# Graph attention and expert layer: value weights in float32 strips, and weight loads in 4 KB rows

## The edit

Wv joins the matrices that are multiplied in float32 strips: its chunks come right after those of Wk (order Wq, Wk, Wv, then Wiq and Wik), its groups are evacuated with the bias like those of Wk, and the cast and the subtraction of its chunks, the split of x, the scaled copy and the transposes of the values are gone. Every chunk is loaded by two DMAs, each with rows of 4 KB. The first Wiv chunk (20) is now the one that is split in quarters. In split chunks TensorE does all products with the high part first and those with the low part after them. The small products of the edge keys come before chunk 2 instead of after it.

```diff
-NATURAL = (WV, WIV, W2)
+NATURAL = (WIV, W2)
...
-ORDER = [(WQ, 0), (WQ, 1), (WQ, 2), (WQ, 3), (WV, 0), (WK, 0), (WK, 1), (WK, 2), (WV, 1), (WK, 3)]
-ORDER += [(WIQ, 0), (WIQ, 1), (WV, 2), (WIK, 0), (WIK, 1), (WIQ, 2), (WV, 3), (WIQ, 3), (WIK, 2), (WIK, 3)]
+ORDER = [(m, i) for m in (WQ, WK, WV) for i in range(CPM)]
+ORDER += [(m, i) for pair in (0, 2) for m in (WIQ, WIK) for i in (pair, pair + 1)]
...
-GROUPS = [(WQ, i) for i in range(CPM)] + [(WK, 0), (WK, 1)]
+GROUPS = [(WQ, i) for i in range(CPM)] + [(WK, 0), (WK, 1), (WV, 0), (WV, 1)]
...
-EARLY = (4, 8, 12)
-
-HALVES = 4
+EARLY = (20,)
...
         def landed(engine, c):
-            engine.wait_ge(w_landed[c % RING], 16 * (c // RING + 1))
+            engine.wait_ge(w_landed[c % RING], 32 * (c // RING + 1))
...
-                if c == HALVES:
-                    sp.dma_start(ring[:, c % RING, 0:KG // 2], weights[c][:, 0:KG // 2]).then_inc(half_landed, 16)
-                    sp.dma_start(ring[:, c % RING, KG // 2:KG], weights[c][:, KG // 2:KG])\
-                        .then_inc(w_landed[c % RING], 16)
-                else:
-                    sp.dma_start(ring[:, c % RING], weights[c]).then_inc(w_landed[c % RING], 16)
+
+                for half in (slice(0, KG // 2), slice(KG // 2, KG)):
+                    sp.dma_start(ring[:, c % RING, half], weights[c][:, half]).then_inc(w_landed[c % RING], 16)
...
-            act.copy(x_hi[:, :, :], xc[:, :, :]).then_inc(x_hi_done, 1)
...
             def value_hi(i):
-                act.wait_ge(v_ready, i + 1)
+                act.wait_ge(evac, GROUPS.index((WV, i)) + 1)
...
-            early_split_hi(4)
-            early_split_hi(8)
-            act.wait_ge(rstd_n_ready, 1)
-            value_rows(0)
...
             value_hi(0)
-            early_split_hi(12)
-            split_hi(16)
-            value_rows(1)
-            split_hi(20)
+            value_hi(1)
+            early_split_hi(20)
             softmax_exp(0)
-            value_hi(1)
             softmax_exp(1)
...
-                    to, count = quad(k, i), KG
-                row = {WQ: 0, WK: 1, WIQ: 2, WIK: 3}[m]
+                    to, count = quad({WK: k, WV: v}[m], i), KG
+                row = {WQ: 0, WK: 1, WIQ: 2, WIK: 3, WV: 4}[m]
...
-            def value_tiles(i):
-                dve.wait_ge(vT_done, i + 1)
-                dve.tensor_tensor(quad(v, i), tiles(aux[3], KG), column(bias[:, 4, KG * i:KG * (i + 1)], KG), ALU.add)\
-                    .then_inc(v_ready, 1)
...
+                else:
+                    pe.wait_ge(hi_done, SPLIT.index(c) + 1)
+                    for i in range(KG):
+                        w_high(i)
+                    pe.wait_ge(lo_done, SPLIT.index(c) + 1)
+                    for i in range(KG - 1):
+                        w_low(i)
+                last = w_low(KG - 1)
                 last.then_inc(chunk_done, 1)
...
+            group_chunk(4, xn, ready_normed)
             group_chunk(5, xn, ready_normed)
-            group_chunk(6, xn, ready_normed)
-            group_chunk(7, xn)
+            for c in range(6, 10):
+                group_chunk(c, xn)
...
-            split_chunk(8, x_hi, x_lo, stat)
-            group_chunk(9, xn)
...
-            values_transposed(0)
-            pair_chunk(10, q)
-            pair_chunk(11, q)
+            group_chunk(10, xn)
+            group_chunk(11, xn)
+            pair_chunk(12, q)
```

More of the change, by code:

```diff
@@ L104, in gnn_ffn_kernel @@
         x1_sq = k2
-        x_hi, x_lo = h_hi, h_lo
         hid = q
@@ L186, in gnn_ffn_kernel @@
         w_landed = [sem(f"w_landed{i}") for i in range(RING)]
-        half_landed = sem("half_landed")
         row_i_ready = sem("row_i_ready")
@@ L212, in gnn_ffn_kernel @@
         early_lo = sem("early_lo")
[L213 to L217, removed]
         cells_out = sem("cells_out")
@@ L446, in early_split_hi @@
                     act.wait_ge(chunk_done, SPLIT[SPLIT.index(c) - PARTS] + 1)
[L447 to L450, removed]
+                landed(act, c)
                 for i in range(KG):
-                    if c == HALVES and i == KG // 2:
-                        landed(act, c)
                     act.copy(w_hi[:, parts_of(c), i], ring[:, c % RING, i])\
                         .then_inc(hi_done if i == KG - 1 else early_hi, 1)
-            def value_rows(h):
-                act.wait_ge(chunk_done, done_count(WV, h))
-                act.activation(cut(nat, h), stat[0:N, :], ACT.Copy, scale=rstd_n[:, 0:1]).then_inc(v_nat, 1)
             def value_hi(i):
-                act.wait_ge(v_ready, i + 1)
+                act.wait_ge(evac, GROUPS.index((WV, i)) + 1)
                 act.copy(quad(v_hi, i), quad(v, i)).then_inc(v_hi_done, 1)
@@ L687, in attention_sum @@
                     .then_inc(ao_ready, 1)
-            dve.wait_ge(x_hi_done, 1)
-            dve.tensor_tensor(x_lo[:, :, :], xc[:, :, :], x_hi[:, :, :].bitcast(F32), ALU.subtract).then_inc(x_lo_done, 1)
             dve.wait_ge(rstd_done, 1)
@@ L699, in _ @@
             edge_codes()
-            early_split_lo(4)
             evacuate(3)
@@ L704, in _ @@
             evacuate(4)
-            early_split_lo(8)
             dve.wait_ge(late_done, 1)
@@ L710, in _ @@
             evacuate(5)
-            value_tiles(0)
             evacuate(6)
             value_lo(0)
-            early_split_lo(12)
             evacuate(7)
+            value_lo(1)
             build_mask()
[L717 to L720, removed]
+            for g in range(8, 12):
+                evacuate(g)
+            evacuate(12)
             scores(0)
             scores(1)
[L723 to L727, removed]
+            evacuate(13)
+            early_split_lo(20)
+            evacuate(14)
             normalise(0)
-            evacuate(13)
+            evacuate(15)
             normalise(1)
@@ L903, in split_chunk, with w_high, w_low @@
                 m, kg, h = chunk_of(c)
-                if c not in EARLY:
-                    pe.wait_ge(lo_done, SPLIT.index(c) + 1)
                 out_ = to[0:N, first:end]
-                for i in range(KG):
-                    kt = KG * kg + i
+                def w_high(i):
+                    if c in EARLY:
+                        pe.wait_ge(*((hi_done, SPLIT.index(c) + 1) if i == KG - 1 else (early_hi, early_count(c, i))))
+                    kt, w = KG * kg + i, w_hi[:, parts_of(c), i, first:end]
+                    nc.tensor.matmul(out_, hi[:, kt], w, start=(m != W2 and kt == 0), stop=False)
+                    nc.tensor.matmul(out_, lo[:, kt], w, start=False, stop=False)
+                def w_low(i):
                     if c in EARLY:
                         pe.wait_ge(*((lo_done, SPLIT.index(c) + 1) if i == KG - 1 else (early_lo, early_count(c, i))))
[L911 to L914, removed]
+                    kt = KG * kg + i
+                    return nc.tensor.matmul(out_, hi[:, kt], w_lo[:, parts_of(c), i, first:end], start=False,
+                                            stop=(kt == KT - 1))
+                if c in EARLY:
+                    w_high(0)
+                    for i in range(1, KG):
+                        w_high(i)
+                        w_low(i - 1)
+                else:
+                    pe.wait_ge(hi_done, SPLIT.index(c) + 1)
+                    for i in range(KG):
+                        w_high(i)
+                    pe.wait_ge(lo_done, SPLIT.index(c) + 1)
+                    for i in range(KG - 1):
+                        w_low(i)
+                last = w_low(KG - 1)
                 last.then_inc(chunk_done, 1)
@@ L940, in _ @@
             strips(stat, 256, ones, rdiag[:, 0], True, True).then_inc(rstd_done, 1)
-            pair_chunk(2, xc)
             pe.wait_ge(key_w_ready, 1)
@@ L946, in _ @@
                                  start=True, stop=True).then_inc(keys_done, 1)
+            pair_chunk(2, xc)
             pair_chunk(3, xc)
-            pe.wait_ge(x_lo_done, 1)
-            pe.wait_ge(evac, 1)
-            split_chunk(4, x_hi, x_lo, stat)
             def ready_normed(kt):
@@ L954, in ready_normed @@
                     pe.wait_ge(xn_ready, kt // KG + 1)
+            group_chunk(4, xn, ready_normed)
             group_chunk(5, xn, ready_normed)
-            group_chunk(6, xn, ready_normed)
-            group_chunk(7, xn)
+            for c in range(6, 10):
+                group_chunk(c, xn)
             pe.wait_ge(late_landed, 32)
             nc.tensor.transpose(aux[3][:, 0:2 * KT], late_rows[:, :], ident[0:2 * KT, 0:2 * KT]).then_inc(late_done, 1)
-            split_chunk(8, x_hi, x_lo, stat)
-            group_chunk(9, xn)
[L964 to L969, removed]
-            pe.wait_ge(late_out, 1)
-            values_transposed(0)
-            pair_chunk(10, q)
-            pair_chunk(11, q)
+            group_chunk(10, xn)
+            group_chunk(11, xn)
+            pair_chunk(12, q)
+            pe.wait_ge(late_out, 1)
+            pe.wait_ge(src_ready, 1)
```

(11 more changed lines are left out.)

## The computation

```python
h = layernorm(x)
q = h @ wq.T + bq;  k = h @ wk.T + bk;  v = h @ wv.T + bv
q2 = heads(q @ wiq.T + biq); k2 = heads(k @ wik.T + bik); v2 = heads(v @ wiv.T + biv)
scores = q2 @ k2.T / 8 + mask(edges, edge types)      # 16 heads of 64
x = x + (softmax(scores) @ v2) @ wo.T + bo
f = layernorm(x)
gate = softmax over the top 2 of (f @ Wr + br)
x = x + sum_e gate[:, e] * (gelu(f @ W1[e] + b1[e]) @ W2[e] + b2[e])
```

## Where the time went without the edit

| what | value |
|---|---|
| time, median of 3 runs | 124.54 us (124.34 to 124.74) |
| the profiled execution's own time | 124.72 us |
| its span | 122.6 us |
| TensorE matmul busy | 117.6 us (96%) |
| TensorE weight load busy | 100.4 us (82%) |
| VectorE busy | 76.5 us (62%) |
| ScalarE busy | 50.2 us (41%) |
| HBM read | 38.34 MB, 316 GB/s over the span |
| chain that ended last | PE 70%, DMA 17%, DMA issue 5%, VectorE 3% |

### Profiler output for the unedited kernel

One profiled execution on the slowest core, in us unless ns is written; L12 is line 12 of the kernel. 1 busy time (PEld: TensorE's weight loads), 2 busy tenths in 40 slices (PEclk: granted clock), 3 DMA queues, 4 the chain that ended last, 5 costly groups with the idle time before them and its releaser, 6 DMA issues.

```text
span 122.6 us, 4247 instructions
## 1 busy us (share of the span) xinstructions
PE 117.6 (96%) x1898; PEld 100.4 (82%) x1898; DVE 76.5 (62%) x168; ACT 50.2 (41%) x94; POOL 15.7 (13%) x46
## 2 busy tenths in 40 slices
PE   5999998999999999999999999999999999999991
PEld 2489885898699979986998676789998899979690
DVE  5564849964812918461797999604974529599331
ACT  4082074004283500602799929269123224691000
POOL 7302059990000000000000000000000010000000
PEclk9999999999999999999999999999999999999999
DMA  4999999999999999999999999999999300000022
GB/s 119 414 390 420 333 418 419 428 419 417 420 417 407 420 419 422 425 422 414 414 414 422 417 422 323 411 422 419 414 419 403 128 5 5 0 0 0 5 61 68
DMA packets 6621, 39.00 MB, mean 318 GB/s; under 512 B 1254, under 2 KB 1718, under 8 KB 2124
## 3 DMA queue, kind: packets, MB, share of 16 engines
q1 hardware_dynamic: 6348, 38.59, 77.5%
q10 hardware_dynamic: 256, 0.15, 0.6%
HBM read 38.34 MB, written 0.39 MB: 316 GB/s over the span
## 4 chain that ended last, share of the span: by engine, by line
PE 70%; DMA 17%; SPq 5%; DVE 3%; ACT 1%; issue 1%; DVEq 0%
PE acc L851 33%; DMA ring<-weights 17%; PE stat L912 5%; PE stat L914 4%; PE stat L913 4%; PE acc L912 2%; PE aux L912 2%; SPq L353 2%; PE acc L914 2%; PE aux L914 2%; PE aux L913 2%; PE acc L913 2%; PE aux L851 2%; PE aux L979 1%; DVE part L761 1%; PE aux L1021 1%
## 5 line engine op out<-in xcount | busy, mean ns | idle before, releaser
L851 PE MATMUL acc<-k,ring 128*64 128x96 f32 x704 | 31.0, 247 | 0.0
L851 PEld LDWEIGHTS acc<-k,ring 128*64 128x64 f32 x704 | 29.5, 137 | 0.8 <-issue 0.4
L442 ACT CAST w_hi<-ring 128x2048 fp32r<-128x2048 f32 x9 | 16.8, 1899 | 14.1 <-DMA ring<-weights 14.1
L851 PE MATMUL acc<-q,ring 128*64 128x96 f32 x512 | 22.2, 247 | 0.0
L851 PEld LDWEIGHTS acc<-q,ring 128*64 128x64 f32 x512 | 21.3, 137 | 1.0 <-issue 0.8
L663 DVE TENSOR_TENSOR w_lo<-ring,w_hi 128x2048 fp32r<-128x2048 f32 x9 | 20.4, 2283 | 0.1
L417 POOL TENSOR_SCALAR hot<-scratch,ecol_f,code 128x96 bf16<-128x96 f32 x12 | 11.1, 935 | 6.1 <-DVE code L607 6.1
L851 PEld LDWEIGHTS acc<-xc,ring 128*64 128x64 f32 x256 | 10.8, 138 | 1.1 <-DMA ring<-weights 0.8
L851 PE MATMUL acc<-xc,ring 128*64 128x96 f32 x256 | 11.4, 248 | 0.0
L454 ACT CAST w_hi<-ring 128x512 fp32r<-128x512 f32 x12 | 6.5, 616 | 10.7 <-DMA ring<-weights 10.7
L670 DVE TENSOR_TENSOR w_lo<-ring,w_hi 128x512 fp32r<-128x512 f32 x12 | 7.6, 697 | 3.2 <-ACT w_hi L454 3.2
(11 more groups left out here) (190 smaller groups left out, 170.9 us busy)
## 6 DMA issues: line engine op xcount, KB each, us to landing
ring<-weights SPq DMA_DIRECT2D x35, 1024.0 KB, 19.1
ring<-weights SPq DMA_DIRECT2D x2, 512.0 KB, 12.1
x_sb<-xT SPq DMA_DIRECT2D x1, 240.0 KB, 3.0
out<-v2n_all SPq DMA_DIRECT2D x1, 192.0 KB, 2.1
out<-v2n_all SPq DMA_DIRECT2D x2, 96.0 KB, 1.7
x_sb<-xT ACTq DMA_DIRECT2D x1, 144.0 KB, 2.8
b_all<-b SPq DMA_DIRECT2D x6, 16.0 KB
cols_sb<-cols SPq DMA_DIRECT2D x1, 56.0 KB, 6.1
```

Source lines behind the costliest of these rows:

```text
L442: act.copy(w_hi[:, parts_of(c)], ring[:, c % RING]).then_inc(hi_done, 1)
L851: last = nc.tensor.matmul(to[j:j + STRIP, first:first + N], w[:, j:j + STRIP], rhs, start=start, stop=stop)
```

## Measured

Slower: a run takes 3.6% more time than it did.

The changed kernel takes 129.09 us (median of 4 executions, 128.42 to 130.16) against 124.64 us for the kernel before measured beside it: a ratio of 1.0363, 95% interval 1.0321 to 1.0405. It is slower, where 122.0 us was forecast. The profile is of the execution of 130.16 us.

What follows compares the result with a forecast made beforehand. TensorE was taken as the bound from about 33 us, with loads and splits setting the pace before. 124.54 us less 2.7 of removed TensorE time plus 0.2 lost to loads gave 122.0 us, range 120.8 to 124.6.

Steps and rivals of the forecast that it cites:

- stays the bound: From about 33 us TensorE bounds the stage and later stays the bound, so the 2.7 us gain should reach the end.
- a strip chunk at 2.69 us: Wv chunks: three float32 strip chunks take 8.07 us, 2.69 each, against 2.94 for a split chunk; four times 0.25 saved.
- The sizes of the removed work: On TensorE: 0.7 us of waits, 1.0 us of value transposes, 1.0 us from cheaper Wv chunks; 2.7 us in sum.
- the 2 us of transposes and cheaper chunks: Wv on TensorE: two sets of value transposes, 1.0 us, and four strip chunks replacing split ones, 1.0 us.
- TensorE's waits for the low parts of two Wv chunks: Before about 33 us TensorE waits twice for the low part of a Wv chunk; 0.7 us in all removed.
- 0.2 us lost to the loads: Up to about chunk 8, early chunks run at the pace of the transfers, which takes back 0.2 us.
- A dip to 279 GB/s: Loads while chunk 4 with 4 KB rows moved: 279 GB/s, taken as passing since a later stretch showed 430.
- The other side of the forecast: Smaller rows load slower: 0.7 us lost per chunk, 36 chunks at 3.2 us, 129 us in all; slower had chance 0.18.

## Review

### Why the prediction was wrong

The forecast was 122.0 us, faster than before; the kernel takes 129.09.

**The main cause.** With Wv in strips of 64 columns, chunks 4 to 19 of the 36 weight chunks are one run of float32 strips, and TensorE uses up 256 instructions (128 matmuls with their weight loads) in about 5.5 us. The instructions come from memory in 16 KB packets, and while weights stream at over 400 GB/s a packet comes only every 6.1 to 6.4 us: it starts 3.7 to 3.9 us after TensorE has entered the block before. TensorE stops 0.5 to 0.9 us at seven blocks in a row, 4.5 us in all between its matmuls and 5.9 us between its weight loads. With the strips alone, rows of 8 KB kept, the kernel took 127.71 us and had six such gaps; with two loads of 4 KB rows for each chunk alone it had none; with the same instructions and the loads from chunk 10 on cut to an eighth the gaps ended once the traffic had gone. In the kernel before, each split Wv chunk has 12 matmuls instead of 64, and in that time the next block arrived: between 17 and 73 us no gap of this kind stands there. Of the 5.8 us by which the two profiled executions differ, 3.9 lie in the stretch from chunk 4 to chunk 20, where the gaps are, and 1.9 before it. The Trainium skill, in "Runtime: NRT & Kernel Launch", section "Instruction fetch mechanics", says that instructions come in 16 KiB blocks of 256 and that crossing a border is mostly hidden. The block size agrees with the 128 matmuls between gaps; that it is hidden does not hold in the long run of strips, where a crossing cost up to 0.9 us.

**The step that failed.** The prediction said that TensorE "stays the bound" later, so that what it no longer does is saved to the end. It priced a strip chunk at 2.69 us from three in a row and carried that to sixteen in a row. Three chunks are 1.5 blocks, and the three that it was read from outran nothing; that a block can come late was to be seen at most in one wait of 0.45 us at 15.57 us, after another three. In a long run two chunks cost about 6.3 us instead of 5.4. The stretch from chunk 4 to chunk 20 was to become some 2 us shorter and became 3.9 us longer: the 2 us were saved, and about 6 us of gaps came on top.

**What held.** The sizes of the removed work: with the loads from chunk 10 on cut to an eighth that stretch takes 45.0 us without its gaps against 47.1 before, the 2 us of transposes and cheaper chunks. TensorE's waits for the low parts of two Wv chunks, 0.7 us, are gone too. From chunk 20 on the length did not change, 56.3 us in both kernels, so nothing was given back there.

**The second step that failed.** The prediction counted 0.2 us lost to the loads, around chunk 8; the profiled execution lost 1.9 us before chunk 4. A dip to 279 GB/s, while the one chunk with 4 KB rows was loaded in the kernel before, was taken for passing. In the long run that was nearly right: in the slices between 15 and 73 us the rate is 402 to 416 GB/s against 407 to 428. The Trainium skill, in "DMA: Bandwidth & Descriptors", section "iDMA fabric", gives 408.7 GB/s for a stream of 1 MiB loads with 4 KiB rows, and these slices, with loads of 512 KB, agree. At the start a dip passes too, but there nothing is in store: 282 GB/s between 3 and 6 us against 423 before, so chunk 0 begins 1.7 us late. In two of the four executions TensorE's clock also drops to its lower level after the idle time, and in the profiled one of them chunk 0 takes 1.2 us longer. With this loading alone, Wv left as it was, the kernel before slowed to 127.96 us. Whether the shorter rows or the second load of each chunk makes the dip is open.

**The other side of the forecast.** It gave 129 us for slow loads that would bound the whole kernel, loads ending at about 119 us. That the time came near is a coincidence, as the mechanism was another: the loads end at about 102 us, some 4 us later than before, and TensorE's waits after chunk 0 are not for weights.

### What to carry to other kernels

A TensorE stage has a budget of instructions beside its budget of columns: where many short matmuls follow each other under full load traffic, compare the time of 256 instructions (5.5 us here) with the time that the next packet of instructions takes to come (6.1 to 6.4 us here), and look for gaps marked "issue" at a fixed count of instructions. Work with few instructions between such stretches may be what feeds them, so the price of a short run must not be carried to a long one. A change of the loads is judged first at the start, where no weights stand ready yet and an idle TensorE can lose its clock as well.

### What the runs showed of the hardware that was not expected

- Beside weight loads at 402 to 416 GB/s, 16 KB blocks of TensorE instructions came 6.1 to 6.4 us apart, and TensorE went on 1.2 to 1.6 us after one had landed. A packet started 3.7 to 3.9 us after TensorE had entered the block before; with the same instructions and the weight loads cut to an eighth it started at most 0.9 us after.
- With waits for chunk 0 of 2.3 and 3.3 us the granted clock fell (means of 0.7 and 0.5 in stretches of 3 us, between its levels of 2.4 and 1.2 GHz); with a wait of 0.3 us it did not.
- Loads of 64 partitions with rows of 8 KB, two for each chunk, ran at 212 to 323 GB/s; loads of 128 partitions with the same rows at 407 to 428.
